# Denominators of the first attention half from f16 halves of q, the low half split between VectorE and GpSimd

## The chip, the cores and the metric

The kernel runs on one NeuronCore of a Trainium2 chip. The metric is the time of one execution on the device in microseconds (us), the median of several. TensorE multiplies matrices, VectorE and ScalarE do elementwise work, GpSimd does elementwise work more slowly, SyncE only issues DMAs. Each engine works through its own instruction queue in order and waits on semaphores where the code says so.

## The reference

The input is x, 8 images of 256 channels and 64 x 64 pixels. Two layers follow; this case touches only the first.

```
x = x + L0(gn(x));  x = x + L1(gn(x))        # gn: group norm over 32 groups
L0:  qkv = conv1x1(x)                        # 768 channels
     agg = grouped conv1x1(depthwise 5x5(qkv))
     ms  = concat(qkv, agg) as 64 heads of q, k, v with 8 channels each
     q, k = relu(q), relu(k)
     kv  = k^T [v, 1]                        # per head 8 x 9
     out = (q kv)[:, :8] / ((q kv)[:, 8] + 1e-15)
     return conv1x1(out)                     # 512 -> 256 channels
L1:  3x3 convolution with rounding to 10 mantissa bits, bias
```

The "direct heads" are the 32 heads whose q, k and v come straight from qkv. Their denominator, q times the sum of k over the pixels, is the value that this change computes in another way.

## The kernel before, in words

Three phases follow each other: `phase_direct` (0 to about 1235 us; normalisation, the projection to q, k, v, and the direct heads), `phase_conv` (the 5x5 convolution) and `phase_out` (the other 32 heads, the output, and layer 1). Only `phase_direct` is changed.

In `phase_direct` an image is cut into 8 chunks (`NCH`) of 512 pixels. The projection is six passes T = 0 to 5 over the 8 chunks. Passes 0 and 1 give k and v of the first half of the heads, 2 and 3 those of the second half, 4 and 5 give q, which ScalarE writes with Relu in f32 into `RF` (L380). Each pass is also copied by ScalarE (even chunks) and VectorE (odd chunks, L535) into a grid `G` of f32, and SyncE stores one grid of 2.3 MB per pass to DRAM (L242). After passes 1 and 4 come 9 groups of transposes and the sums of k^T v.

The images are software-pipelined. `body(b)` runs the passes of image b, and during its first 20 chunks (T = 0, 1 and half of 2; index i) each engine also runs `attend(b - 1, i)`, the attention of the image before it. For chunk s of that image, at i = 2s:

- TensorE `denominators(s)` (L790): for 4 tiles of 128 pixels and 2 halves of the heads, one f32 matmul with q as the weights (128 x 128) and `DF` (128 x 16, the mean of k, one column per head) as the moving operand, 8 matmuls per chunk. `den_full` is signalled at the end.
- VectorE `reciprocals(s)`: reads the bank into `dsum` (L572, gives `den_read`, for which the next chunk's denominators wait), then the reciprocal `rden` (L576).
- ScalarE `repeat_reciprocals(s)` (L411): spreads `rden` to `rdx`.
- TensorE `spread(s - 1)` (L807): 8 transposes of `rdx` into PSUM.
- VectorE `scale_q(s - 1)` (L582): q times the spread reciprocals into `qf`.

At odd i = 2s + 1 ScalarE makes the f16 high half of `qf` of chunk s - 1 (L418), GpSimd its low half (L333), TensorE multiplies the output of chunk s - 2 (`output`, 12 matmuls of 512 columns, from `d_qhl`), VectorE adds x to it (`add_x`, L590) in a buffer `XR[n % 2]`, and SyncE stores it (`store_o`, L254) and loads the next x into the same buffer (`load_xr`, L248). As there are two buffers, `load_xr(n + 2)` waits until `store_o(n)` has landed, and SyncE, in order, issues nothing else in that time: not the store of the next chunk, and not the store of a grid.

For the next image, during pass 5, ScalarE and GpSimd write the f16 high halves of x (L373, L340) and VectorE and GpSimd the low halves (L523, L344): `x_low` on VectorE, `split_x` on GpSimd. `stats` (L487) on VectorE reads the x of the image after that, as its DMA lands, in steps i = 4 to 19 of the next body.

Bodies 1 to 6 have all of this; body 7 has no next image, and the attention of the last image runs after the last body with no projection beside it (the tail).

`phase_out` computes its denominators already from f16 halves, with `matmul_pairs` (L116, L117, L118: high by high, low by high, high by low): 24 matmuls per chunk, of `o_QD` and `o_DM`.

Of the kernel before, what the change touches and what calls it, by code (L numbers as in the profile page):

```python
# [120 lines left out]
def phase_direct(nc, K):  # L121
# [4 lines left out]
    with ExitStack() as st:  # L126
# [17 lines left out]
        XR = [sb(f"XR{i}", [128, 2, CHUNK], f32) for i in range(2)]  # L144
        zero = sb("zero", [128, 1], f32)
# [17 lines left out]
        LINKS = 16  # L163
# [4 lines left out]
        const_in, const_done = signal("const_in", 4, 16), signal("const_done", 2)  # L168
# [18 lines left out]
        df_ready = signal("df_ready", 2)  # L187
# [39 lines left out]
        with nc.Block() as block:  # L227
# [81 lines left out]
            def _(pool):  # L309
# [16 lines left out]

                def attend(b, i):
                    n = i // 2 - 1
                    if i % 2 and 0 <= n < NCH:

                        for t in range(2):
                            pool.wait_ge(qh_done.sem, qh_done.at(b, 2 * n + t))
                            pool.tensor_tensor(A["qhl"][n % 2][:, t, 1, :], A["qf"][n % 2][:, t, :],  # L333
                                               A["qhl"][n % 2][:, t, 0, :], ALU.subtract).then_inc(ql_done.sem, 1)
# [23 lines left out]
            def _(act):  # L358
# [54 lines left out]

                def scaled_q_high(b, n):
                    act.wait_ge(o_full.sem, o_full.at(b, 2 * (n - 2) + 1))
                    for t in range(2):
                        act.wait_ge(qf_done.sem, qf_done.at(b, 2 * n + t))
                        act.activation(A["qhl"][n % 2][:, t, 0, :], A["qf"][n % 2][:, t, :], ACT.Copy)\  # L418
                            .then_inc(qh_done.sem, 1)
# [8 lines left out]
                def attend(b, i):  # L428
                    s = i // 2
                    if i % 2 == 0 and s < NCH:  # L430
                        repeat_reciprocals(b, s)
                    elif i % 2 and 1 <= s <= NCH:
                        scaled_q_high(b, s - 1)

                def body(act, b, attends, more):
# [27 lines left out]
                    for n in range(NCH):  # L463
                        write_grid(b, 5, n)
                        if more:
                            x_high(b + 1, n)
                        if n == 4:
                            copy_bdt(b, 1)
# [5 lines left out]
            def _(dve):  # L474
# [76 lines left out]
                def averages(b, t):  # L551
# [9 lines left out]
                    nc.vector.tensor_scalar(DF[:, t, :], K.headsel[:], KS[:, t, 1:2], None, ALU.mult)\  # L561
                        .then_inc(df_ready.sem, 1)
# [6 lines left out]
                def reciprocals(b, n):  # L569
# [6 lines left out]
                    nc.vector.reciprocal(A["rden"][n % 2][:], A["dsum"][n % 2][:]).then_inc(rd_done.sem, 1)  # L576

# [49 lines left out]
                def first(dve):  # L627
                    dve.wait_ge(const_in.sem, const_in.at(0, 3))
                    nc.vector.tensor_copy(K.id16[:], K.id32[:]).then_inc(const_done.sem, 1)
# [21 lines left out]
                def attend(b, i):  # L651
                    s = i // 2
                    if i % 2 == 0:
                        if s < NCH:
                            reciprocals(b, s)
                        if 1 <= s <= NCH:
# [4 lines left out]
                def body(dve, b, attends, more):  # L661
# [29 lines left out]
                    for n in range(NCH):  # L691
                        write_grid(b, 5, n)
                        if more:
                            x_low(b + 1, n, 0)
                    projection_low(b, 1)
# [6 lines left out]
            def _(pe):  # L702
# [75 lines left out]
                def denominators(b, n):  # L778
                    if n == 0:
                        pe.wait_ge(df_ready.sem, df_ready.at(b, 1))  # L780
                        pe.wait_ge(q_relu.sem, q_relu.at(b, 15))

                    if n == 0:
                        pe.wait_ge(tk_low.sem, tk_low.at(b, 2 * NG - 2))
                    else:
                        pe.wait_ge(den_read.sem, den_read.at(b, n - 1))
                    for p4 in range(4):
                        for t in range(2):
                            c = (p4 * 2 + t) * 16
                            ins = nc.tensor.matmul(ps(("den", n))[:, c:c + 16],  # L790
                                                   view(RF, t * NPIX + n * CHUNK + p4 * 128, (1, 128)), DF[:, t, :],
                                                   start=True, stop=True)
# [34 lines left out]
                def first(pe):  # L827
                    pe.wait_ge(const_done.sem, const_done.at(0, 1))
# [909 lines left out]
def build(nc, NB, xp, wqkvT, dwf, pwT, wpT, w1T, b1, ident, mask, hsel, zsel, out, scratch=None, upto=3):  # L1738
# [10 lines left out]
    with ExitStack() as st:  # L1749
# [5 lines left out]
        K.id16 = sb("id16", [128, 128], f16)  # L1755
# [57 lines left out]
```

## Time and profile before

| | before |
|---|---|
| median of 3 runs | 3234.88 us (3229.91 to 3242.64) |
| the profiled execution | 3240.34 us |
| its span in the trace | 3238.5 us |
| mean granted TensorE clock | 0.976 |
| TensorE matmul busy | 3032.7 us (94%) |
| VectorE busy | 1938.8 us (60%) |
| ScalarE busy | 1397.0 us (43%) |
| GpSimd busy | 1227.8 us (38%) |

Busy time is the time in which an engine executes; the granted clock is the share of the full 2.4 GHz that TensorE's clock had. In the rows below a time stamp is in us from the start of the span, the next number is the duration (from the first start to the last end, where a row merges several), and a bracket holds the idle time of the engine just before, with what ended it. The load of weights (PEld) runs ahead of the matmul (PE) that uses them. Chunks are counted from 0.

### The profile page before, as it was taken

The numbers are of one execution on the slowest core, as the hardware profiler recorded it, in microseconds if no ns is written. First come the engines' busy times: TensorE is split into PE (matmuls) and PEld (weight loads), VectorE is DVE, ScalarE is ACT, GpSimd is POOL, SyncE is SP. The second block draws the span as 40 slices with busy tenths as digits, with TensorE's granted clock in tenths as the row PEclk, the third lists the DMA queues.
The fourth block names the chain that finished last, engine by engine and source line by source line (L and its number), as shares of the span: only waits on it lengthen the run. The fifth ranks groups of instructions, "written<-read, shape, count | busy, mean of one in ns | idle before, by whom it ended". The sixth has DMA issues, their size and how long they took to land. (4 is left out here: it accounts for less than half of the span.)

```text
span 3238.5 us, 72707 instructions
## 1 busy us (share of the span) xinstructions
PE 3032.7 (94%) x28192; PEld 2068.9 (64%) x28192; DVE 1938.8 (60%) x3459; ACT 1397.0 (43%) x2097; POOL 1227.8 (38%) x850
## 2 busy tenths in 40 slices
PE   3999999989999996999999999999977999999999
PEld 1566665656556665888888888888853555555454
DVE  7665665757666553445445445445457788777773
ACT  2636454454636344555555555555412222222220
POOL 4133131404133115554454454454434443544430
PEclk9999999999999998999999999999978999999999
DMA  5574756666474548676676576676343433443331
GB/s 201 173 253 139 216 172 187 187 179 188 146 246 130 179 160 199 153 169 149 153 166 154 143 168 157 154 167 154 95 129 104 132 117 114 145 134 125 115 113 72
DMA packets 310029, 504.95 MB, mean 156 GB/s; under 512 B 20528, under 2 KB 203952, under 8 KB 297392
## 3 DMA queue, kind: packets, MB, share of 16 engines
q1 hardware_dynamic: 309680, 500.09, 54.4%
q8 instruction: 244, 4.00, 0.5%
q14 instruction: 105, 0.86, 0.1%
HBM read 277.06 MB, written 222.95 MB: 154 GB/s over the span
## 5 line engine op out<-in xcount | busy, mean ns | idle before, releaser
L1715 PE MATMUL bank<-o_XQ,o_w 128*128 128x512 f16 x2304 | 517.0, 383 | 4.0 <-POOL o_XQ L1352 4.0
L994 POOL TENSOR_TENSOR c_Xv<-c_Pv,c_Xv 128x1088 f16<-128x1088 f32 x128 | 275.7, 2187 | 540.6 <-ACT c_Xv L1012 540.6
L1715 PEld LDWEIGHTS bank<-o_XQ,o_w 128*128 128x128 f16 x2304 | 225.1, 98 | 273.2 <-issue 8.9
L116 PE MATMUL bank<-c_W5k,c_Xk 128*128 128x128 f16 x2048 | 353.5, 220 | 22.4 <-DVE c_Xk L1049 18.1
L116 PE MATMUL bank<-c_W5v,c_Xv 128*128 128x128 f16 x2048 | 351.1, 219 | 3.3 <-issue 3.3
L117 PE MATMUL bank<-c_W5k,c_Xk 128*128 128x128 f16 x2048 | 353.4, 220 | 0.0
L118 PE MATMUL bank<-c_W5k,c_Xk 128*128 128x128 f16 x2048 | 353.4, 220 | 0.0
L117 PE MATMUL bank<-c_W5v,c_Xv 128*128 128x128 f16 x2048 | 351.1, 219 | 0.0
L118 PE MATMUL bank<-c_W5v,c_Xv 128*128 128x128 f16 x2048 | 351.1, 219 | 0.0
L116 PE MATMUL bank<-d_XH,d_wqh 128*128 128x512 f16 x768 | 294.4, 383 | 31.9 <-DVE d_XL L523 12.0
L117 PE MATMUL bank<-d_XH,d_wql 128*128 128x512 f16 x768 | 294.1, 383 | 0.0
L118 PE MATMUL bank<-d_XL,d_wqh 128*128 128x512 f16 x768 | 293.6, 382 | 0.0
L333 POOL TENSOR_TENSOR d_qhl<-d_qf,d_qhl 128x512 f16<-128x512 f32 x128 | 145.7, 1160 | 365.3 <-ACT d_qhl L418 365.3
L340 POOL TENSOR_TENSOR d_XH<-d_X,d_zero 128x512 f16<-128x512 f32 x64 | 81.0, 1265 | 522.3 <-PE bank L118 505.9
L994 POOL TENSOR_TENSOR c_Xq<-c_Pq,c_Xq 128x1088 f16<-128x1088 f32 x128 | 275.7, 2190 | 0.0
L1332 POOL TENSOR_TENSOR o_qhl<-o_qf,o_qhl 128x512 f16<-128x512 f32 x128 | 146.6, 1166 | 288.0 <-ACT o_qhl L1402 288.0
L1069 DVE SCALAR_TENSOR_TENSOR c_Q<-bank,c_Q 128x512 f16<-128x512 f32 x128 | 88.6, 692 | 250.3 <-ACT c_Q L1030 250.3
L535 DVE COPY d_G<-bank 128x512 f32<-128x512 f32 x192 | 131.4, 685 | 158.8 <-PE bank L118 82.4
L1395 ACT ACTIVATE o_rdx<-o_rden 128x1024 f32<-128x1024 f32 x64 | 67.6, 1057 | 366.5 <-DVE o_rden L1542 366.5
L386 ACT ACTIVATE d_G<-bank 128x512 f32<-128x512 f32 x192 | 114.6, 598 | 250.5 <-PE bank L118 250.1
L116 PEld LDWEIGHTS bank<-c_W5k,c_Xk 128*128 128x128 f16 x2048 | 201.7, 98 | 23.2 <-issue 23.2
L1055 DVE SCALAR_TENSOR_TENSOR c_KT<-bank,c_KT 128x512 f16<-128x512 f32 x128 | 88.3, 690 | 200.2 <-ACT c_KT L1019 200.2
(180 smaller groups left out, 8119.1 us busy)
## 6 DMA issues: line engine op xcount, KB each, us to landing
grids<-d_G SPq DMA_DIRECT2D x48, 2312.0 KB, 11.4
c_Pk<-grids SPq DMA_DIRECT2D x32, 1156.0 KB, 8.1
c_Pv<-grids SPq DMA_DIRECT2D x32, 1156.0 KB, 13.4
c_Pq<-grids SPq DMA_DIRECT2D x32, 1156.0 KB, 17.5
d_X<-xp SPq DMA_DIRECT2D x32, 1024.0 KB, 13.5
d_XR<-xp SPq DMA_DIRECT2D x64, 512.0 KB, 4.2
x1a<-d_XR SPq DMA_DIRECT2D x64, 512.0 KB, 5.9
qconv<-c_Q SPq DMA_DIRECT2D x256, 128.0 KB, 6.5
```

The costliest lines, as they stand in the source:

```text
L116: nc.tensor.matmul(out, wh, mh, start=start, stop=False)
L117: nc.tensor.matmul(out, wl, mh, start=False, stop=False)
L118: return nc.tensor.matmul(out, wh, ml, start=False, stop=stop)
L333: pool.tensor_tensor(A["qhl"][n % 2][:, t, 1, :], A["qf"][n % 2][:, t, :], A["qhl"][n % 2][:, t, 0, :], ALU.subtract).then_inc(ql_done.sem, 1)
L340: pool.tensor_tensor(XH[:, 1, cols(n)], X[:, 1, cols(n)], view(zero, 0, (0, CHUNK)), ALU.add)\
L386: act.activation(view(G[T % 3], grid_offset(n), (GRID, 2), (GW, 16), (1, 16)), view(ps(("p", T, n)), 0, (256, 2), (16, 16), (1, 16)), ACT. ...
L535: nc.vector.tensor_copy(view(G[T % 3], grid_offset(n), (GRID, 2), (GW, 16), (1, 16)), view(ps(("p", T, n)), 0, (256, 2), (16, 16), (1, 16)))\
L994: pool.tensor_tensor(rows_of_blocks(kind, odd, i, 1), grid_rows(kind, odd, i), rows_of_blocks(kind, odd, i, 0), ALU.subtract).then_inc(spl ...
L1055: nc.vector.scalar_tensor_tensor(view(KT[m % 2], 512, (1, 512)), ps("k", m)[:], 0.0, view(KT[m % 2], 0, (1, 512)), ALU.max, ALU.subtract)\
L1069: nc.vector.scalar_tensor_tensor(view(Q16[odd], (2 * m * 2 + 1) * NBLK, *dims), view(ps("q", m), 0, (NBLK, 2), (1, NBLK)), 0.0, view(Q16[o ...
L1332: pool.tensor_tensor(A["qhl"][n % 2][:, t, 1, :], A["qf"][n % 2][:, t, :], A["qhl"][n % 2][:, t, 0, :], ALU.subtract).then_inc(ql_done.sem, 1)
L1715: ins = nc.tensor.matmul(ps(("c", i))[:], w1[:, tap * 2 + kt, mt * 128:(mt + 1) * 128], view(XQ[par], kt * PADW * PADW + (8 * n + tap // 3 ...
```

## The change

q of the direct heads is split into an f16 high half `RH` (ScalarE, two activations per chunk) and an f16 low half `RL` (two subtractions per chunk). `direct_q_high(0)` stands in pass 5 after chunk 2, `direct_q_high(1)` at step 0 of `attend`, and the one for chunk s + 1 at step 2s behind `repeat_reciprocals(s)`. The low half is made by VectorE for chunk 0 (in pass 5 after chunk 4), and for chunks 1 and 2 (at steps 0 and 2, between `reciprocals` and `scale_q`), and by GpSimd for chunks 3 to 7 (first thing in steps 4 to 12). `RH` has two buffers, `RL` one. `DF` is also split into two f16 halves `DM`, and `denominators` becomes 24 f16 matmuls that wait for the low half of their chunk. A constant that nothing read (`id16`) goes. The diff without the declarations:

```diff
@@ gpsimd
+                def direct_q_low(b, n):
+                    pool.wait_ge(den_full.sem, den_full.at(b, n - 1))
+                    for t in range(2):
+                        pool.wait_ge(rs_high.sem, rs_high.at(b, 2 * n + t))
+                        pool.tensor_tensor(RL[:, t, :], RF[:, t, cols(n)], RH[n % 2][:, t, :],
+                                           ALU.subtract).then_inc(rs_low.sem, 1)
                 def attend(b, i):
                     n = i // 2 - 1
+                    if i % 2 == 0 and 3 <= i // 2 + 1 < NCH:
+                        direct_q_low(b, i // 2 + 1)
                     if i % 2 and 0 <= n < NCH:
@@ scalar
+                def direct_q_high(b, n):
+                    act.wait_ge(den_full.sem, den_full.at(b, n - 2))
+                    act.wait_ge(q_relu.sem, q_relu.at(b, NCH + n))
+                    for t in range(2):
+                        act.activation(RH[n % 2][:, t, :], RF[:, t, cols(n)], ACT.Copy).then_inc(rs_high.sem, 1)
                 def attend(b, i):
                     s = i // 2
+                    if i == 0:
+                        direct_q_high(b, 1)
                     if i % 2 == 0 and s < NCH:
                         repeat_reciprocals(b, s)
+                    if i % 2 == 0 and 2 <= s + 1 < NCH:
+                        direct_q_high(b, s + 1)
                     elif i % 2 and 1 <= s <= NCH:
                         scaled_q_high(b, s - 1)
@@ scalar, pass 5
+                        if n == 2:
+                            direct_q_high(b, 0)
@@ vector, averages
-                    nc.vector.tensor_scalar(DF[:, t, :], K.headsel[:], KS[:, t, 1:2], None, ALU.mult)\
-                        .then_inc(df_ready.sem, 1)
+                    link(nc.vector.tensor_scalar(DF[:, t, :], K.headsel[:], KS[:, t, 1:2], None, ALU.mult))
+                    link(nc.vector.tensor_copy(DM[:, t, 0, :], DF[:, t, :]))
+                    nc.vector.tensor_tensor(DM[:, t, 1, :], DF[:, t, :], DM[:, t, 0, :], ALU.subtract)\
+                        .then_inc(dm_ready.sem, 1)
@@ vector
+                def direct_q_low(b, n):
+                    dve.wait_ge(den_full.sem, den_full.at(b, n - 1))
+                    for t in range(2):
+                        dve.wait_ge(rs_high.sem, rs_high.at(b, 2 * n + t))
+                        nc.vector.tensor_tensor(RL[:, t, :], RF[:, t, cols(n)], RH[n % 2][:, t, :], ALU.subtract)\
+                            .then_inc(rs_low.sem, 1)
@@ vector, attend
                         if s < NCH:
                             reciprocals(b, s)
+                        if s < 2:
+                            direct_q_low(b, s + 1)
                         if 1 <= s <= NCH:
                             scale_q(b, s - 1)
@@ vector, pass 5
+                        if n == 4:
+                            direct_q_low(b, 0)
@@ tensor
                 def denominators(b, n):
                     if n == 0:
-                        pe.wait_ge(df_ready.sem, df_ready.at(b, 1))
-                        pe.wait_ge(q_relu.sem, q_relu.at(b, 15))
-                    if n == 0:
+                        pe.wait_ge(dm_ready.sem, dm_ready.at(b, 1))
                         pe.wait_ge(tk_low.sem, tk_low.at(b, 2 * NG - 2))
                     else:
                         pe.wait_ge(den_read.sem, den_read.at(b, n - 1))
+                    pe.wait_ge(rs_low.sem, rs_low.at(b, 2 * n + 1))
                     for p4 in range(4):
                         for t in range(2):
                             c = (p4 * 2 + t) * 16
-                            ins = nc.tensor.matmul(ps(("den", n))[:, c:c + 16],
-                                                   view(RF, t * NPIX + n * CHUNK + p4 * 128, (1, 128)), DF[:, t, :],
-                                                   start=True, stop=True)
+                            q = [v[:, t, p4 * 128:(p4 + 1) * 128] for v in (RH[n % 2], RL)]
+                            ins = matmul_pairs(nc, ps(("den", n))[:, c:c + 16], q, (DM[:, t, 0, :], DM[:, t, 1, :]), True, True)
                     ins.then_inc(den_full.sem, 1)
```

## Rows read from the trace of the kernel before

**Rows 1.** Groups of instructions by line, 0 to 1225 us: busy, mean ns, idle before, releasers.
```profile
L790 PE MATMUL bank<-d_DF,d_RF 128*128 128x16 f32 x1024 | 121.1, 260 | 0.7 <-DVE d_dsum L572 0.4 <-issue 0.3
L116 PE MATMUL bank<-d_qhl,d_WE 128*128 128x512 f16 x256 | 99.8, 390 | 11.6 <-DVE d_XR L590 10.7 <-POOL d_qhl L333 1.0
L590 DVE SCALAR_TENSOR_TENSOR d_XR<-bank,d_XR 128x512 f32<-128x512 f32 x126 | 83.9, 687 | 89.5 <-DMA d_XR<-xp 67.1 <-PE bank L118 21.9
```

**Rows 2.** Timeline, weight loads, around the denominators of chunk 2, body 2.
```profile
316.17 1.97 PEld L790 LDWEIGHTS bank<-d_DF,d_RF 128*128 128x128 f32 x16
317.97 0.94 PEld L807 LDWEIGHTS bank<-id,d_rdx 128*128 128x128 f32 x8
```

**Rows 3.** Timeline, matmuls, first f16 denominator matmul of a chunk in phase_out and what follows.
```profile
2602.07 0.17 PE L116 MATMUL bank<-o_DM,o_QD 128*128 128x16 f16 x1
...
2602.67 1.07 PE L1673 MATMUL bank<-id,o_rdx 128*128 128x128 f32 x8
```

**Rows 4.** Timeline of SyncE's DMA issues in body 2.
```profile
307.04 0.54 SPq L242 DMA_DIRECT2D grids<-d_G  x1
...
325.57 0.40 SPq L254 DMA_DIRECT2D x1a<-d_XR  x1
...
342.93 3.39 SPq L254 DMA_DIRECT2D x1a<-d_XR  x1
356.26 0.37 SPq L248 DMA_DIRECT2D d_XR<-xp  x1
```

**Rows 5.** Timeline in body 2: waits for transfers, and TensorE's longest wait.
```profile
322.91 0.69 DVE L487 BATCH_NORM_STATS2 d_stat<-d_X 128x6 f32<-128x512 f32 x1 [2.14 <-DMA d_X<-xp]
...
360.60 1.29 DVE L590 SCALAR_TENSOR_TENSOR d_XR<-bank,d_XR 128x512 f32<-128x512 f32 x2 [7.47 <-DMA d_XR<-xp]
361.44 0.38 PE L116 MATMUL bank<-d_qhl,d_WE 128*128 128x512 f16 x1 [2.04 <-DVE d_XR L590]
```

**Rows 6.** Timeline of VectorE, end of pass 5 and start of body 2.
```profile
303.13 0.68 DVE L535 COPY d_G<-bank 128x512 f32<-128x512 f32 x1
303.73 2.48 DVE L523 TENSOR_TENSOR d_XL<-d_X,d_XH 128x512 f16<-128x512 f32 x2
306.14 0.68 DVE L535 COPY d_G<-bank 128x512 f32<-128x512 f32 x1
306.74 0.92 DVE L523 TENSOR_TENSOR d_XL<-d_X,d_XH 128x512 f16<-128x512 f32 x1
...
308.87 0.29 DVE L572 TENSOR_SCALAR d_dsum<-bank 128x128 f32<-128x128 f32 x1 [0.88 <-PE bank L790]
```

**Rows 7.** Timeline of VectorE, ScalarE and GpSimd, chunk 4 of body 2.
```profile
333.85 0.29 DVE L572 TENSOR_SCALAR d_dsum<-bank 128x128 f32<-128x128 f32 x1 [1.70 <-PE bank L790]
334.18 0.95 DVE L576 RECIPROCAL d_rden<-d_dsum 128x128 f32<-128x128 f32 x1
335.05 1.31 DVE L582 SCALAR_TENSOR_TENSOR d_qf<-d_RF,d_KS,bank 128x512 f32<-128x512 f32 x2
...
341.64 0.29 DVE L572 TENSOR_SCALAR d_dsum<-bank 128x128 f32<-128x128 f32 x1 [1.69 <-PE bank L790]
...
335.16 1.06 ACT L411 ACTIVATE d_rdx<-d_rden 128x1024 f32<-128x1024 f32 x1 [2.40 <-DVE d_rden L576]
336.14 1.15 ACT L418 ACTIVATE d_qhl<-d_qf 128x512 f16<-128x512 f32 x2
...
336.85 2.28 POOL L333 TENSOR_TENSOR d_qhl<-d_qf,d_qhl 128x512 f16<-128x512 f32 x2 [5.51 <-ACT d_qhl L418]
```

**Rows 8.** Stretches behind that wait: length, busy PE, PEld, DVE, ACT, POOL, clock, DMA, GB/s.
```profile
363.00:366.00 3.00, 3.00 (x9) 1.10 (x8) 3.00 (x5) 2.10 (x3) 0.65 (x1) 0.53 0.94 268
```

**Rows 9.** Timeline of TensorE in the tail, denominators of chunks 6 and 7.
```profile
1205.53 1.85 PE L790 MATMUL bank<-d_DF,d_RF 128*128 128x16 f32 x16
...
1210.73 1.85 PE L790 MATMUL bank<-d_DF,d_RF 128*128 128x16 f32 x16
```

**Rows 10.** Timeline of GpSimd at the start of body 2, its last low half of x.
```profile
314.22 1.16 POOL L344 TENSOR_TENSOR d_XL<-d_X,d_XH 128x512 f16<-128x512 f32 x1
```

More of the change, by code:

```diff
@@ L144, in phase_direct @@
         XR = [sb(f"XR{i}", [128, 2, CHUNK], f32) for i in range(2)]
+        RH = [sb(f"RH{i}", [128, 2, CHUNK], f16) for i in range(2)]
+        RL = sb("RL", [128, 2, CHUNK], f16)
+        DM = sb("DM", [128, 2, 2, 16], f16)
         zero = sb("zero", [128, 1], f32)
@@ L162, in phase_direct @@
         GN_BANK = 3
-        LINKS = 16
+        LINKS = 20
         wp = sb("wp", [128, 2, 256], f32)
@@ L167, in phase_direct @@
         zeroed = signal("zeroed", 6)
-        const_in, const_done = signal("const_in", 4, 16), signal("const_done", 2)
+        const_in, const_done = signal("const_in", 4, 16), signal("const_done", 1)
         taps_in, pad_zeroed, pad_chain = signal("taps_in", 2, 16), signal("pad_zeroed", 2), signal("pad_chain", 1)
@@ L186, in phase_direct @@
         we_full, we_high, we_low = signal("we_full", 2), signal("we_high", 2), signal("we_low", 2)
-        df_ready = signal("df_ready", 2)
+        dm_ready = signal("dm_ready", 2)
+        rs_high, rs_low = signal("rs_high", 16), signal("rs_low", 16)
         den_full, den_read, rd_done, rx_done = (signal(n, NCH) for n in ("den_full", "den_read", "rd_done", "rx_done"))
@@ L628, in first @@
                     dve.wait_ge(const_in.sem, const_in.at(0, 3))
-                    nc.vector.tensor_copy(K.id16[:], K.id32[:]).then_inc(const_done.sem, 1)
                     nc.vector.tensor_scalar(K.gavg[:], K.mask8[:], 1.0 / D, None, ALU.mult).then_inc(const_done.sem, 1)
@@ L827, in first @@
                 def first(pe):
-                    pe.wait_ge(const_done.sem, const_done.at(0, 1))
+                    pe.wait_ge(const_done.sem, const_done.at(0, 0))
                     pe.wait_ge(w_low.sem, w_low.at(0, 1))
@@ L1754, in build @@
         K.id32 = sb("id32", [128, 128], f32)
-        K.id16 = sb("id16", [128, 128], f16)
         K.mask8 = sb("mask8", [128, 128], f32)
```

## The prediction

> **What bounds the kernel now.** I read the page for the shares of the engines, then the groups by line over the first phase, since the change touches nothing behind it, then the timelines of body 2 and of the tail. TensorE is busy nearly all the time, and the f32 denominators look like a gift: 1024 matmul records, which is 64 chunks of 8 matmuls in 2 records each [rows 1]. The same rows show a second bound. In the whole phase VectorE waited 67.1 us for x to arrive in `XR`, and TensorE waited 10.7 us for the additions that follow [rows 1]. The reader is to see in body 2 where this happens. SyncE stores chunk 0 of the output at 325.57 and chunk 2 at 342.93, and issues the load for chunk 4 only at 356.26, when that second store has landed behind a grid of 2.3 MB; VectorE had waited 7.47 us when it adds chunk 4 at 360.60, and TensorE 2.04 us when it goes on at 361.44 [rows 4, 5]. From the first store to this addition it is 35.0 us of stores and loads in one queue, in which nothing waits for TensorE. So in a body the work up to this point is held by a transfer chain, and what is behind it (outputs 5 to 7, the rest of the passes) has no denominators left in it, as those of chunk 7 are issued ahead of the wait.
>
> **What the change removes.** Weight loads of one chunk's f32 denominators start at 316.17, those of the spread behind it at 317.97: 1.80 us of TensorE per chunk [rows 2]. The f16 form runs in phase_out, 24 matmuls from 2602.07 to the next kind at 2602.67: 0.60 us [rows 3]. That is 1.20 us less per chunk, 9.6 us per image, 77 us for 64 chunks, if TensorE were the bound everywhere.
>
> **What it adds.** ScalarE: 16 activations per image of the kind whose pair takes 1.15 us [rows 7], 9.2 us. GpSimd: 5 pairs of subtractions at 2.28 us [rows 7], 11.4 us. VectorE: 3 pairs, each 0.92 us an operation alone and 2.41 us a pair where GpSimd works beside it (303.73 to 306.14) [rows 6]. Four small operations per image for `DM` behind `averages`; VectorE waits there for ScalarE's first chunk of the pass, so I cost them at nothing, and at 0.5 us per half if that idle time were gone.
>
> **Chunks 3 to 7 inside a body.** The new chain is: dsum, rden, rdx, then the high half of the next chunk, its low half on GpSimd, its denominators. From the dsum at 333.85 to the pair of activations behind rdx at 336.14 it is 2.29 us, 0.71 more until GpSimd can begin, 2.28 for its pair [rows 7]: 5.3 us. With 0.6 for the matmuls and 0.2 to 0.3 of hand-overs a turn of this loop takes at least 6.2 us. TensorE's turn is now 7.79 us (333.85 to 341.64) [rows 7] and would be 6.59. The loop fits, with 0.4 us to spare, and these chunks gain 1.20 us each up to the transfer chain.
>
> **The start of an image.** Here VectorE is the bound, and the change puts three pairs into its queue. In pass 5 the pair for chunk 0 goes ahead of the grid copy at 303.13: that copy moves to 305.5, and TensorE's first projection of the next body, which waits for it, from 305.58 to about 306.3. The copy at 306.14 moves to 308.6 [rows 6], and with it SyncE's store of the grid at 307.04 [rows 4] and the loads of x queued behind it, all by 2.4 us. VectorE then reaches dsum(0) at about 311 and not 308.87. rden ends at 312.2, and the pair for chunk 1, beside GpSimd whose split of x lasts past 314.22 now and later then [rows 10], ends at 314.6. Denominators(1) wait for it; TensorE has had only the projections of chunks 1 and 2 and is idle for 3 to 4 us. Next, dsum(1) at 315.6, rden, rdx, high half of chunk 2 (2.3 + 0.7 us as above) and VectorE's pair (1.8 us, alone): 320.4. scale_q(0) is queued behind that pair, 1.2 us [rows 7]; then high and low half of the scaled q, 3.0 us: output(0) starts near 324 and ends near 326.6. With the additions the store of chunk 0 leaves SyncE at 327.5 to 328.5 in place of 325.57. Were the start hidden completely, this store would still not leave much earlier: VectorE's queue holds `stats` ahead of the addition, and that waited for x until 322.91 [rows 5], on a transfer that the late grid store has pushed back. So the bounds of this term are 0 and, with the rule below, 4.5 us per image; I take 2.4, the delay of the grid copy, for bodies 2, 3, 4 and 6.
>
> A pair of operations with two SBUF inputs on VectorE beside GpSimd takes 2.41 us and not 1.84 [rows 6]: they slow each other, but partly. The Trainium skill (SBUF — State Buffer, "SBUF: two separate sides") says that the shared port pair is an exclusive lock, held for a whole instruction, and that the loser blocks fully. By that each of my subtractions would wait out one of GpSimd's, about 0.9 + 1.1 = 2.0 us each, and the two pairs at the start would cost 3.2 us more per image. The trace does not bear that out in this place.
>
> **The sum.** Bodies 2, 3, 4, 6: the chain of transfers starts 2.4 us later and keeps its 35.0 us; the gain of chunks 3 to 7 becomes a longer wait in the place of the 2.04 us. +9.6 us. Body 5 shows no wait of TensorE at this place, and about 1 us of slack: +1.4. Body 1 has not the pause between loop turns that hides part of the delay, and reaches output(0) 4.7 us late, less the same slack: +3.7. Body 7 loads no x, and its transfers are not the bound: 4.7 us late at output(0), then 5 x 1.20 back, -1.3. Tail: a turn is 5.20 us (1205.53 to 1210.73) [rows 9], all TensorE. Without 1.20 it would be 4.0, but the loop of 6.2 takes its place: +1.0 for four turns, +0.7 at the start, -1.2 in the last chunk: +3.5. Together +16.9 us. A clock term comes on top: after the wait of 2.04 us TensorE ran at a granted clock of 0.53 for 3 us [rows 5, 8], the 1.2 GHz level, which cost 1.4 us. The new waits (3 to 4 us at each start, 2 us per turn in the tail) can cost the same again, 0 to 2 us per image; mostly other waits absorb it. I take 2 us in all. Sum +19 us against the profiled execution: 3240.3 + 19 = 3259. That execution lies 5.5 us above the median of the runs shown, so for the median 3234.9 + 19 = 3254 us.
>
> **Rivals.**
> 1. *The start is hidden, the chain of transfers still binds.* For it: ScalarE and GpSimd have idle time, and the pause between loop turns takes 1.5 us. Against: three pairs stand in VectorE's own queue ahead of what others wait for. Bodies 1 to 6 then change by 0 to +1 each, body 7 by -6, the tail by +3.5: 3232 to 3240 us.
> 2. *The gain reaches the end (the other side).* The place is the load for chunk 4. If the chain of transfers is not fixed but shrinks as its stores are issued sooner, each body keeps its 5 x 1.20 us less the late start: 7 bodies by 1.3 to 6 us, 9 to 42 us less, with the tail +3.5: 3196 to 3229 us. It decides as soon as the 7.47 us of waiting is less than the gain ahead of it. Against: the 35 us pass in landings, which TensorE doesn't touch. Body 7 alone can show it.
> 3. *The clock falls.* Idle TensorE at every start and in every turn of the tail, with projections at half rate behind each: 3 us per body and 6 in the tail on top of my sum: about 3278 us.
> 4. *It doesn't do what it says:* 24 weight loads not hidden behind matmuls of 16 columns. For chunks already running that way the trace has 0.60 us [rows 3], so I give it next to nothing.
>
> **How the numbers follow.** My case 0.55, rival 1 0.22, rival 2 0.10, rival 3 0.13. About 0.5%, 16 us, is what a measurement can tell from no change. My case spreads by some 10 us around 3254, so 3 in 5 of it is slower by over 16 us (0.33), the rest the same (0.22); with rival 3 slower is 0.46, with rival 1 and a little of rival 2 the same is 0.45, faster 0.09. The range goes from the low end of rival 1, 3230, to 3275, which takes in most of rival 3.
>
> **What the profile after would show.** The denominators' group at about 0.6 us per chunk, and TensorE's busy time down by some 75 us with no shorter span. The first dsum of bodies 2 to 6 about 2 us later against pass 5, denominators(1) released by VectorE's subtraction, SyncE's first store 2 to 3 us later, and 33 to 37 us from it to the addition of chunk 4; TensorE's wait for `XR` near 5 us per body where it was 2. In body 7 turns of 6.6 us, in the tail of 6.2. I am wrong if the wait for `XR` does not grow, if turns in the tail stay at 5.2 us, or if the dsum of chunk 1 comes no later than before.

## The result, and the profile after

The changed kernel takes 3263.88 us in the median of four runs (3262.63 to 3266.22), the kernel before 3237.72 us beside it: a ratio of 1.0084, 95% interval 1.0061 to 1.0107. It is slower by 26 us, or 0.84%. Forecast were 3254 us, in a range from 3230 to 3275. The profiled executions lie 24.0 us apart in their spans. The four runs of the kernel before lie a little high: beside the experiments below its median is 3231.3 to 3233.5 us, in 14 to 25 runs each, so the loss may be nearer 31 us.

The page of the kernel after, busy time of each engine:

```profile
span 3262.5 us, 74174 instructions
PE 2984.3 (91%) x28704; PEld 1996.0 (61%) x28704; DVE 2000.6 (61%) x3538; ACT 1460.8 (45%) x2225; POOL 1326.9 (41%) x930
```

TensorE is busy 48.4 us less and the span is longer: what was saved became waiting. The table places the difference. It was made from the timelines of TensorE: a body is counted from the last sum of k^T v of the second half of the heads in one image to the same matmul of the next, the tail from there to the first matmul of `phase_conv`, and `phase_conv` to the first denominator of `phase_out`.

| us | before | after | difference | forecast |
|---|---|---|---|---|
| body 1 | 141.6 | 145.3 | +3.7 | +3.7 |
| bodies 2, 3, 4, 6 | 588.5 | 592.8 | +4.3 | +9.6 |
| body 5 | 142.5 | 150.0 | +7.5 | +1.4 |
| body 7 | 139.5 | 139.2 | -0.3 | -1.3 |
| tail | 78.2 | 81.1 | +2.9 | +3.5 |
| phase_conv | 1156.1 | 1163.9 | +7.8 | 0 |
| phase_out | 840.9 | 839.3 | -1.6 | 0 |

Two more profiled executions with the same code in this place (e3 and e8 below) have 145.1 and 144.0 us as the mean of bodies 1 to 6, where this one of before has 145.4 and the kernel after 148.0. A difference of 1 us a body is within what executions of one kernel scatter. Their tails are 80.8 and 76.1 us, where this one of before has 78.2.

The groups of the kernel after by line over its first phase (busy, mean ns of one, idle time before and who ended it); they answer to [rows 1]:

```profile
L116 PE MATMUL bank<-d_XH,d_wqh 128*128 128x512 f16 x768 | 298.6, 389 | 43.4 <-DVE d_G L562 30.8 <-ACT d_G L400 6.7 <-DVE d_XL L550 5.8
L116 PE MATMUL bank<-d_qhl,d_WE 128*128 128x512 f16 x256 | 102.1, 399 | 29.2 <-DVE d_XR L627 22.9 <-POOL d_qhl L347 6.3
L627 DVE SCALAR_TENSOR_TENSOR d_XR<-bank,d_XR 128x512 f32<-128x512 f32 x128 | 85.4, 688 | 116.7 <-DMA d_XR<-xp 91.2 <-PE bank L118 25.2
L116 PE MATMUL bank<-d_DM,d_RH 128*128 128x16 f16 x512 | 45.1, 170 | 41.5 <-DVE d_RL L612 27.7 <-POOL d_RL L336 13.8
```

VectorE's wait for x went from 71.0 to 91.2 us (the 67.1 of [rows 1] leaves out the last two of the 128 additions, which lie behind 1225 us), TensorE's wait for `XR` from 10.7 to 22.9, and the low half of q holds TensorE for another 41.5. The timelines of body 2 show how. TensorE first (start, duration, what runs, idle time before; "x8" merges eight), then two turns of the tail and the two loop turns of `phase_conv`:

```profile
310.37 0.40 PE L116 MATMUL bank<-d_XH,d_wqh 128*128 128x512 f16 x1 [2.83 <-DVE d_G L562]
318.35 0.18 PE L116 MATMUL bank<-d_DM,d_RH 128*128 128x16 f16 x1 [1.91 <-DVE d_RL L612]
...
337.93 0.17 PE L116 MATMUL bank<-d_DM,d_RH 128*128 128x16 f16 x1
338.54 1.07 PE L844 MATMUL bank<-id,d_rdx 128*128 128x128 f32 x8
...
367.93 0.38 PE L116 MATMUL bank<-d_qhl,d_WE 128*128 128x512 f16 x1 [2.57 <-DVE d_XR L627]
...
1218.48 0.17 PE L116 MATMUL bank<-d_DM,d_RH 128*128 128x16 f16 x1 [1.32 <-POOL d_RL L336]
1224.72 0.17 PE L116 MATMUL bank<-d_DM,d_RH 128*128 128x16 f16 x1 [1.33 <-POOL d_RL L336]
...
1551.31 0.23 PE L116 MATMUL bank<-c_W5k,c_Xk 128*128 128x128 f16 x1 [2.20 <-issue]
1554.21 0.29 PE L118 MATMUL bank<-c_W5k,c_Xk 128*128 128x128 f16 x1 [2.29 <-issue]
1554.30 0.31 PE L116 MATMUL bank<-c_W5k,c_Xk 128*128 128x128 f16 x1
1554.40 0.31 PE L117 MATMUL bank<-c_W5k,c_Xk 128*128 128x128 f16 x1
...
1838.97 0.29 PE L118 MATMUL bank<-c_W5k,c_Xk 128*128 128x128 f16 x1 [3.11 <-issue]
```

The denominators take 0.61 us a chunk (337.93 to 338.54). The reader is to see that the waits sit at the start of the body (310.37, 318.35), where before there was only this one, and behind the load of x (367.93):

```profile
305.58 0.39 PE L116 MATMUL bank<-d_XH,d_wqh 128*128 128x512 f16 x1 [1.53 <-DVE d_XL L523]
```

VectorE of the kernel after in the same body, with the end of pass 5 ahead of it:

```profile
303.61 0.68 DVE L562 COPY d_G<-bank 128x512 f32<-128x512 f32 x1
...
306.62 3.09 DVE L612 TENSOR_TENSOR d_RL<-d_RF,d_RH 128x512 f16<-128x512 f32 x2
309.64 0.68 DVE L562 COPY d_G<-bank 128x512 f32<-128x512 f32 x1
...
314.42 0.27 DVE L601 TENSOR_SCALAR d_dsum<-bank 128x128 f32<-128x128 f32 x1
...
315.60 2.69 DVE L612 TENSOR_TENSOR d_RL<-d_RF,d_RH 128x512 f16<-128x512 f32 x2
...
322.24 1.29 DVE L612 TENSOR_TENSOR d_RL<-d_RF,d_RH 128x512 f16<-128x512 f32 x2 [1.72 <-ACT d_RH L433]
...
338.72 0.29 DVE L601 TENSOR_SCALAR d_dsum<-bank 128x128 f32<-128x128 f32 x1 [0.59 <-PE bank L118]
...
345.41 0.29 DVE L601 TENSOR_SCALAR d_dsum<-bank 128x128 f32<-128x128 f32 x1 [0.59 <-PE bank L118]
...
367.09 1.29 DVE L627 SCALAR_TENSOR_TENSOR d_XR<-bank,d_XR 128x512 f32<-128x512 f32 x2 [7.98 <-DMA d_XR<-xp]
```

The pair for chunk 0 (306.62) holds the grid copy at 309.64, for which TensorE waits until 310.37. A turn of the chunks behind is 6.69 us (338.72 to 345.41), 7.79 before [rows 7]. SyncE's issues, which answer to [rows 4]:

```profile
313.55 0.54 SPq L246 DMA_DIRECT2D grids<-d_G  x1
...
330.86 0.40 SPq L258 DMA_DIRECT2D x1a<-d_XR  x1
...
351.21 3.19 SPq L258 DMA_DIRECT2D x1a<-d_XR  x1
362.82 0.37 SPq L252 DMA_DIRECT2D d_XR<-xp  x1
```

From the first store (330.86) to the addition of chunk 4 (367.09) it is 36.2 us, 35.0 in the same body before. Over bodies 1 to 6 this distance has a mean of 34.8 us (32.8 to 36.2), and of 35.0 before (32.6 to 36.8). The chain of transfers didn't shrink although TensorE beside it needed less; it began later. The first store leaves 34.6 to 34.9 us into each of bodies 2 to 6, before at 32.3 to 32.8. The traces show where the chain really begins: with SyncE's store of the grid ahead of it (313.55, before 307.04). That one leaves 17.3 us into each of bodies 2 to 7, before 14.3, and in every run below 14.3 where VectorE has no pair in pass 5. Output store 0 lands 24.3 to 25.7 us behind it in bodies 2 to 6 of all runs, whether it was issued early or late.

### The profile page after: what moved, and what is told of

Its sections match the earlier page's. It is cut to its first block and busy times, and to the rows that moved or that the text cites. A ratio compares the mean times of both kernels' runs of the same rounds, so it can differ in the third digit from the quotient of the medians.

```text
span 3262.5 us, 74174 instructions
## 1 busy us (share of the span) xinstructions
PE 2984.3 (91%) x28704; PEld 1996.0 (61%) x28704; DVE 2000.6 (61%) x3538; ACT 1460.8 (45%) x2225; POOL 1326.9 (41%) x930
## 6 DMA issues: line engine op xcount, KB each, us to landing
c_Pv<-grids SPq DMA_DIRECT2D x32, 1156.0 KB, 13.4
```

## The experiments

Each time stands beside the median of the kernel before that was measured with it.

**e1: is the low half's work the whole cost?** The kernel after with the high half of q alone; the low half of q is left out of the denominators, and with it all subtractions and a third of the matmuls.

```diff
-    direct_q_low(b, ...)                     # GpSimd's and VectorE's, everywhere
-    pe.wait_ge(rs_low.sem, rs_low.at(b, 2 * n + 1))
+    pe.wait_ge(rs_high.sem, rs_high.at(b, 2 * n + 1))
-    ins = matmul_pairs(..., q, (DM[:, t, 0, :], DM[:, t, 1, :]), True, True)
+    nc.tensor.matmul(..., q_high, DM[:, t, 0, :], start=True, stop=False)
+    ins = nc.tensor.matmul(..., q_high, DM[:, t, 1, :], start=False, stop=True)
```

> The changed kernel without the low half of q (that part of the denominator is left out): no subtraction on VectorE or GpSimd, 16 f16 matmuls per chunk that wait for ScalarE's high half alone. Theory A (the start of each image is late because of VectorE's three pairs of subtractions, and the transfer chain from the first store to the addition of chunk 4 holds the rest): first store of a body back at 33 us from the end of the second pair of passes, where the change has 35.4; 35 us from there to the addition of chunk 4, as before; bodies 1 to 6 within 1 us of the kernel before, TensorE's wait for XR about 5 us each, although it has 1.4 us less per chunk to do; body 7 some 10 us shorter, the tail 4 to 6 us shorter: 3218 to 3235 us in all, with up to 8 us more if phase_conv is longer as in the changed kernel. Rival B (TensorE is the bound, the waits of the change hide it): all 64 chunks gain, about 3150 us. Rival C (ScalarE's high halves make the start late): bodies as in the changed kernel, about 3250 us.

Measured: 3235.80 against 3233.50 us, ratio 1.0005 (0.9994 to 1.0017). Groups of e1, first phase:

```profile
L116 PE MATMUL bank<-d_qhl,d_WE 128*128 128x512 f16 x256 | 102.8, 401 | 52.1 <-DVE d_XR L625 46.0 <-POOL d_qhl L345 5.2
L625 DVE SCALAR_TENSOR_TENSOR d_XR<-bank,d_XR 128x512 f32<-128x512 f32 x128 | 83.4, 686 | 135.1 <-DMA d_XR<-xp 125.4 <-PE bank L118 9.0
```

With all the cost of the subtractions gone and more than the whole gain kept, the kernel is no faster than before. Bodies 1 to 6 are 144.7 us on average (145.4 before), and TensorE's wait for `XR` has grown from 10.7 to 46.0. Body 7, which loads no x of a next image, shows a gain: 132.7 for 139.5, where I had expected 10 us. The tail is 1.6 us shorter, where I had expected 4 to 6; `phase_conv` is 4.6 us longer.

**e2: what do the new waits cost alone?** The kernel after, with all its halves and waits, but the f32 matmuls of before in place of the f16 ones.

```diff
-    ins = matmul_pairs(nc, ps(("den", n))[:, c:c + 16], q, (DM[:, t, 0, :], DM[:, t, 1, :]), True, True)
+    ins = nc.tensor.matmul(ps(("den", n))[:, c:c + 16], view(RF, t * NPIX + n * CHUNK + p4 * 128, (1, 128)), DF[:, t, :], start=True, stop=True)
```

> The changed kernel with all its halves and waits, but the old 8 f32 matmuls per chunk: what the halves cost by themselves. Theory A: the start is late as in the changed kernel and by about 1.2 us per chunk more in the first two, so bodies 1 to 6 are 4 to 5 us longer than before, body 7 some 7 us longer, the tail's turn 7.4 us and the tail 13 us longer: about 3285 us. If the f16 matmuls themselves or the longer code made the change slow, this is near the kernel before, 3235 to 3245 us.

Measured: 3290.91 against 3233.50 us, ratio 1.0187 (1.0167 to 1.0206). So the halves and their waits cost 57 us, and the f16 matmuls give back 27 of the 77 that they save. Here no wait for x over 4 us is left in any body: TensorE's own work, with the late start, fills it. From the first store to the addition of chunk 4 it is only 30.7 to 32.5 us in bodies 2 to 6, as that store leaves 36.6 to 38.1 us into the body; from the grid's store to the addition it is 52.1 us on average, in the kernel before 53.5, after 52.6, and in e1, e4, e8 and e10 51.6 to 52.2. So the stretch that holds is the one from the grid's store on, and not 35 us from the first store. Bodies 1 to 6 together take 893.1 us and 888.1 in the kernel after: of 6 x 8 x 1.20 = 58 us that the f16 matmuls save, 5 arrive, and then the chain of transfers binds. Body 7 and the tail give 22 (148.4 + 93.9 against 139.2 + 81.1).

**e4: f32 for the first three chunks.** Chunks 0 to 2 keep the f32 matmuls, chunks 3 to 7 take the halves, GpSimd makes all low halves, and VectorE has none in its queue.

```diff
-    if i == 0: direct_q_high(b, 1)            # and the calls of pass 5, and VectorE's direct_q_low
-    if i % 2 == 0 and 2 <= s + 1 < NCH:
+    if i % 2 == 0 and 3 <= s + 1 < NCH:
         direct_q_high(b, s + 1)
+    if n >= 3: pe.wait_ge(rs_low.sem, rs_low.at(b, 2 * (n - 3) + 1))
+    if n < 3:  ins = nc.tensor.matmul(..., DF[:, t, :], ...)      # f32, as before
```

> f32 matmuls as before for chunks 0 to 2, halves and f16 matmuls as in the change for chunks 3 to 7: VectorE gets none of the subtractions. Theory A: the start is back (first store at 33 us), bodies 1 to 6 within 1 us of the kernel before, since the transfer chain absorbs 4 x 1.2 us; body 7 some 6 us shorter, tail turns of 6.2 us, 3.5 us longer: 3230 to 3236 us, up to 8 us more if phase_conv is longer. Rival B (the gain reaches the end once the start is in time): 1.2 us for each of 35 chunks, 42 us less, about 3197 us. Rival C (GpSimd's pairs slow the rest): bodies still 2 us longer than before, about 3250 us.

Measured: 3235.80 against 3233.50 us, ratio 1.0011 (1.0001 to 1.0020). The late start is gone: the first store leaves 32.5 to 33.4 us into bodies 2 to 6. The gain of the five other chunks still doesn't arrive: bodies 1 to 6 are 145.1 us (145.4 before), body 7 is 134.0, 5.5 less, near its 5 x 1.20. TensorE's wait for `XR` is 25.8 us.

**e10: f32 for chunk 0 alone.** This takes VectorE's pair out of pass 5 and leaves those for chunks 1 and 2.

```diff
-    if n == 2: direct_q_high(b, 0)            # ScalarE, pass 5
-    if n == 4: direct_q_low(b, 0)             # VectorE, pass 5
+    if n >= 1: pe.wait_ge(rs_low.sem, rs_low.at(b, 2 * (n - 1) + 1))
+    if n < 1:  ins = nc.tensor.matmul(..., DF[:, t, :], ...)      # f32, as before
```

> The changed kernel with an f32 matmul for chunk 0 alone: VectorE keeps the pairs for chunks 1 and 2, and loses the one in pass 5 that pushes back its grid copies and with them the store of the grid and the loads of x. If that pair is most of the late start: first store of a body near 33.5 us from the end of the second pair of passes (35.4 in the changed kernel, 32.8 before), bodies 1 to 6 about 146 us, 3246 to 3254 us. If the wait of denominators(1) and (2) for VectorE is most of it: first store at 34.5 or later, 3256 to 3262 us.

Measured: 3239.04 against 3232.68 us, ratio 1.0019 (1.0008 to 1.0029). The 3246 to 3254 us that I had thought of were too slow. The span is 25.2 us shorter than that of the kernel after (3237.2 for 3262.5); against the kernel before measured beside each, 6 us are left of 26. Bodies 1 to 6 are 4.1 us shorter each than in the kernel after, as short as those of e8 (143.9 and 144.0 us), and the first store leaves after 32.5 to 32.9 us again. VectorE in e10, the pair for chunk 1:

```profile
309.35 2.19 DVE L610 TENSOR_TENSOR d_RL<-d_RF,d_RH 128x512 f16<-128x512 f32 x2
```

It starts 17.0 us into the body, in the kernel after 19.3 (315.60). The grid's store leaves 14.3 us into each body again. The two pairs that e10 keeps in VectorE's queue cost the first store of bodies 2 to 6 nothing that can be seen; there the pair in pass 5 makes the late start. In bodies 1 and 7 they still cost it 1.8 and 2.5 us (31.9 us into both, before 30.1 and 29.4).

**e5, e6, e7: the chain of transfers taken away.** In all three `add_x` writes its sum into `RF`, in the columns of the chunk, where q is no longer needed, and the store reads it there. The buffer `XR[n % 2]` is then free once the addition has read it, and `load_xr(n + 2)` waits for that addition and not for the landing of a store. e5 is the kernel before with this, e6 the kernel after, e7 is e4.

```diff
     def load_xr(b, n):
-        sp.wait_ge(xr_out[n % 2].sem, xr_out[n % 2].at(b, n // 2 - 1))
+        sp.wait_ge(o_done.sem, o_done.at(b, 2 * (n - 2) + 1))
     def store_o(b, n):
-        ... XR[n % 2][:])
+        ... RF[:, :, cols(n)])
     def add_x(b, n):
-        nc.vector.scalar_tensor_tensor(XR[n % 2][:, mt, :], ...
+        nc.vector.scalar_tensor_tensor(RF[:, mt, cols(n)], ...
     # ScalarE, passes 4 and 5, ahead of writing RF:
+        act.wait_ge(xr_out.sem, xr_out.at(b, -1))
```

> The kernel before, with one thing changed: add_x writes the output into the place of q of the same chunk in RF, which is no longer needed, and the store reads it there. A load of x into XR then waits for VectorE's addition two chunks back and no longer for a store to land, so the transfer chain is cut. Theory A (SyncE's order of stores and loads holds each body up to chunk 4): VectorE's waits for XR nearly vanish (67 us before), bodies 1 to 6 fall from 145.4 us on average to about 141.5, near the two that had no wait of TensorE, body 7 and the tail unchanged: 20 to 25 us less, about 3212 us. Rival F (the bandwidth of the transfers binds, not their order): the loads come as late as before, at most 5 us less, 3228 to 3234 us.

> The changed kernel with the same cut of the chain. Theory A: the late start (output of chunk 0 some 4.7 us late) is now repaid by 5 x 1.2 us behind it, so bodies 1 to 6 are 140 to 141.5 us (148.1 in the changed kernel), body 7 about 139, the tail as in the changed kernel: 3218 to 3226 us, about 40 us below the changed kernel but not below the kernel before with the same cut. Rival F: 3255 to 3264 us.

> f32 matmuls for chunks 0 to 2, f16 from chunk 3, and the cut of the chain. Theory A: start in time and the gain kept: bodies 1 to 6 about 135.5 us (145.1 with the chain), body 7 134 us, tail 80 us: 3175 to 3185 us, clearly below both kernels. Rival F: 3225 to 3235 us. Rival G (GpSimd's and ScalarE's loop of 6.2 us or VectorE binds once the chain is gone): 139 us bodies, about 3200 us.

Measured against 3231.28 us: e5 3214.44, ratio 0.9951 (0.9934 to 0.9967); e6 3219.99, 0.9963 (0.9949 to 0.9977); e7 3183.06, 0.9852 (0.9835 to 0.9868). Groups of e5, then of e7:

```profile
L116 PE MATMUL bank<-d_qhl,d_WE 128*128 128x512 f16 x256 | 97.6, 381 | 1.0 <-POOL d_qhl L332 1.0
L590 DVE SCALAR_TENSOR_TENSOR d_RF<-bank,d_XR 128x512 f32<-128x512 f32 x128 | 87.6, 688 | 44.2 <-PE bank L118 43.1 <-DMA d_XR<-xp 0.7
```

```profile
L116 PE MATMUL bank<-d_qhl,d_WE 128*128 128x512 f16 x256 | 98.3, 384 | 3.1 <-POOL d_qhl L346 3.1
L623 DVE SCALAR_TENSOR_TENSOR d_RF<-bank,d_XR 128x512 f32<-128x512 f32 x128 | 87.1, 689 | 47.6 <-PE bank L118 43.4 <-DMA d_XR<-xp 3.7
```

VectorE's wait for x falls from 67.1 us to 0.7 and 3.7. SyncE of e7 in body 2, each store and the load behind it:

```profile
329.49 0.91 SPq L258 DMA_DIRECT2D x1a<-d_RF  x1
330.60 1.07 SPq L252 DMA_DIRECT2D d_XR<-xp  x1
336.18 0.40 SPq L258 DMA_DIRECT2D x1a<-d_RF  x1
336.77 0.37 SPq L252 DMA_DIRECT2D d_XR<-xp  x1
342.87 0.40 SPq L258 DMA_DIRECT2D x1a<-d_RF  x1
```

Loads leave 0.6 us to 1.1 us behind the start of a store, and stores follow at the 6.7 us of TensorE's turn. The gain that e4 could not realise now arrives: from e5 to e7 bodies 1 to 6 go from 851.2 to 819.8 us, 5.2 us each of 5 x 1.20 = 6.0. The same chain removed from the kernel after (e6) brings less: its bodies are only 1.5 us shorter than those of e5, since it has the late start, and 3.7 us longer than those of e7, though e7 has three f32 chunks more, 3.6 us of TensorE. So the halves of the first three chunks cost some 7 us a body once no chain covers them. e7 beats both kernels.

**e9: e7 with f32 denominators in the last image.** There the loop through ScalarE and GpSimd is the longest thing.

```diff
-    if n >= 3: pe.wait_ge(rs_low.sem, ...)
+    if n >= 3 and not last(b): pe.wait_ge(rs_low.sem, ...)
-    if n < 3:
+    if n < 3 or last(b):
```

> The hybrid with the cut chain (3183 us), and f32 matmuls for all chunks of the last image, whose attention runs in the tail with nothing beside it. Theory A (in the tail the loop of dsum, rden, rdx, high half, low half sets a turn of 6.2 us where TensorE alone needs 5.2): turns of 5.2 us again, the tail 76 us instead of 79.8, 3178 to 3181 us. Rival: the extra turn time is hidden by the stores at the end, no change.

Measured: 3182.49 against 3232.68 us, ratio 0.9842 (0.9826 to 0.9858). The last four turns of the tail are 5.20 us again, for 6.22 to 6.44 in e7, as was expected. The tail goes from 79.8 to 77.5 us, too little to tell e9 from e7 by the times.

**e3, e8: does the place of `phase_conv` in TensorE's code matter?** The kernel before with matmuls of 16 columns that nobody reads, at the start of TensorE's work, where it waits for its first data: 546 in e3, 192 in e8. 

```diff
+    for _ in range(546):    # 192 in e8
+        nc.tensor.matmul(bank[0][:, 0:16], wqh[:, 0, 0:128], wqh[:, 0, 0:16], start=True, stop=True)
```

> The kernel before with 546 matmuls of 16 columns more at TensorE's very start, where it waits for the first image: as many instructions as the change adds to TensorE's program. In the changed kernel phase_conv took 7.7 us longer, with a second wait for issue (2.3 and 3.1 us) behind each of TensorE's two loop turns. Theory D (that comes from where the loop stands in TensorE's instruction stream): the same second wait appears, phase_conv is 5 to 8 us longer, 3241 to 3246 us. Rival E (it comes from something else in the change, such as the place of buffers or DMA timing): phase_conv as before within 1 us, 3235 to 3238 us.

> The kernel before with 192 matmuls of 16 columns more where TensorE waits at its start: the change adds 192 matmuls with their weight loads to TensorE's program (3 copies of the attention x 8 chunks x 8), and these 5 us lie in 10 us of idle time, unlike the 546 of the run before, which were 4.6 us too many there. Theory D (a second wait for issue behind each turn of TensorE's loop in phase_conv comes from where the loop stands in the instruction stream): phase_conv 5 to 8 us longer, 3240 us. Rival E (it does not): phase_conv as before within 1 us, 3231 to 3236 us.

Measured: e3 3240.51 against 3233.50 us, ratio 1.0021 (1.0009 to 1.0032); e8 3235.36 against 3231.28, 1.0009 (0.9997 to 1.0020). 192 is what the change adds to TensorE's program. In e3 the padding ran until 31.4 us and held the first work back by 4.6 us, which can be most of its 7, and `phase_conv` took 1156.3 us as before: taken alone, this spoke against the idea. In e8 it took 1164.0, and its first loop turn looks like that of the kernel after. TensorE at this turn, of the kernel before and of e8:

```profile
1534.28 0.23 PE L116 MATMUL bank<-c_W5k,c_Xk 128*128 128x128 f16 x1 [2.14 <-issue]
1534.35 0.22 PE L117 MATMUL bank<-c_W5k,c_Xk 128*128 128x128 f16 x1
1534.40 0.22 PE L118 MATMUL bank<-c_W5k,c_Xk 128*128 128x128 f16 x1
```

```profile
1523.33 0.23 PE L116 MATMUL bank<-c_W5k,c_Xk 128*128 128x128 f16 x1 [2.31 <-issue]
1526.11 0.29 PE L116 MATMUL bank<-c_W5k,c_Xk 128*128 128x128 f16 x1 [1.78 <-issue]
```

The kernel before has one wait per turn; e8 has a second one, a few matmuls behind the first. The phase took 1163.5 to 1164 us in the three kernels with a second wait over 1.7 us in both turns (after, e6, e8), 1161.0 in e10 (1.75 and 1.00 us), and 1154 to 1158 in those without one. e1 is an exception, 1160.7 with none: its trace has waits for issue of 1.13, 1.12 and 0.86 us instead, each some 60 us behind a turn or the phase's start, 3.1 of its 4.6 us. The code of this phase is the same in all of them; only what stands ahead of it in TensorE's stream differs. Each of these is one execution. That padding far ahead of the phase can bring the second wait is shown by e8; that the place in the stream is what decides is the nearest reading and not shown by itself, as e3 has more padding and no such wait. Which places are bad is open.

## Why the prediction was right, and where it was not

**The saving (right).** 1.20 us a chunk was forecast, and 0.61 us for a chunk was measured for the 0.60 taken from [rows 3].

**The gain is lost in the transfer chain (right, and shown).** First store to addition of chunk 4 stayed at 34.8 us. The start of the chain was put one link too late: it is the grid's store and not the first store of the output, as e2 shows. e1 and e4 keep the chain and get nothing measurable in bodies 1 to 6 (its mean length is 33.9 and 33.8 us there, 33.9 in e8); e7 removes it and gets 5.2 of 6.0 us. The reading in the prediction that nothing in the chain waits for TensorE is what these runs bear out, but for body 1 of the kernel after and for e2, where the store of chunk 1 leaves at the end of its addition. Rival 1, the hidden start, falls with the first store, which leaves 2.2 us later in a body. Rival 2, the gain that reaches the end, falls with e1, in which the gain is at its largest. It is true in body 7 alone, as its text said, and there only of a variant with a punctual start (e4, -5.5 us).

**TensorE's wait for `XR` (half right).** 5 us a body was forecast, and 22.9 us in all, 3.8 for each of bodies 1 to 6, was measured. The longest in body 2 is 2.57 us at 367.93, where 2.04 stood before [rows 5]: part of the wait moved to other places, such as the low half of q and the start of the body.

**The late start (right in kind, its term too small).** The first store was forecast at 327.5 to 328.5 for 325.57, and moved by 2.2 us against its body in bodies 2 to 6, 4.6 in body 1 and 5.2 in body 7, where 4.7 was forecast. But what counts in bodies 2 to 6 is the grid's store, which the prediction moved by 2.4 us and took as the term: it moved by 3.0. Against e10, which lacks only the halves of chunk 0 in pass 5 and their f16 matmuls, a body is 4.1 us longer: these 3.0 us and 1 us of a chain that was longer in this one execution (52.6 for 51.6 in bodies 2 to 6). e10 shows that the halves in pass 5 do it, and the grid copy that starts at the end of VectorE's pair (309.64) that it is the pair and not ScalarE's part. The cause was given as three pairs in VectorE's queue; in bodies 2 to 6 two of them cost little. At denominators(1) TensorE was to be idle for 3 to 4 us and was for 1.9 or 3.3; its first projection, put 0.7 us later, came 1.3 later.

**Body 5 and the equal share (wrong).** Body 5 was put at +1.4 us because TensorE did not wait there in the trace of before; it took +7.5. Bodies 3, 4 and 6 were put at +2.4 each and took +1.1, 0.0 and +0.2. The chain's length scatters by 4 us between bodies of one execution of before and by 3.4 of after, and I had read the slack of body 5 from one draw: in e3 and e8, with the same code, body 5 is 144.4 and 145.1 us and not 142.5. Bodies 1 to 6 together came out at +15.5 for +14.7; their parts did not. That the sum fits so well is luck in part: against e3 and e8 bodies 1 to 6 of the kernel after are 17.7 and 24.3 us longer.

**The price of a subtraction (wrong term).** A pair beside GpSimd was put at 2.41 us, and a pair alone at 1.84. Measured: 3.09 and 2.69 us beside GpSimd in the kernel after, 2.19 in e10 where only part lies beside it, 1.29 alone. The 0.92 us of [rows 6] that I took for "alone" was itself partly beside GpSimd. GpSimd in the same stretch, with VectorE beside it or not:

```profile
306.12 1.48 POOL L354 TENSOR_TENSOR d_XH<-d_X,d_zero 128x512 f16<-128x512 f32 x1
307.68 1.48 POOL L358 TENSOR_TENSOR d_XL<-d_X,d_XH 128x512 f16<-128x512 f32 x1
...
315.15 1.03 POOL L354 TENSOR_TENSOR d_XH<-d_X,d_zero 128x512 f16<-128x512 f32 x1
...
319.26 1.16 POOL L358 TENSOR_TENSOR d_XL<-d_X,d_XH 128x512 f16<-128x512 f32 x1
```

Alone VectorE needs 0.64 us an operation and GpSimd 1.03 or 1.16; together each takes about 1.5 (3.09 / 2 and 1.48). The Trainium skill (SBUF — State Buffer, "SBUF: two separate sides") says that the shared port pair is held for a whole instruction and that the other engine is blocked meanwhile. I had weighed this with the wrong 0.92, got 2.0 us, and said that the trace did not bear it out. With the durations alone it would give 0.64 + 1.03 to 1.16, an estimate of 1.7 to 1.8 us by that page, and the runs show 1.5: the trace agrees with its direction, that each engine holds the other up, and not with all of its size. As VectorE's busy time this term is small: +1.0 us an image for the two contended pairs, and -0.6 for the one alone. But the pair in pass 5 stands ahead of the grid copy, and its 3.0 us are the 3.0 us by which the grid's store leaves late.

**The loop and the tail (right).** A turn in the tail is 6.24 us (1218.48 to 1224.72), forecast 6.2, for 5.20 [rows 9], with TensorE released by GpSimd's subtraction. The tail lost 2.9 us for a forecast of 3.5, though this sum alone proves little, as with the code of before it is 76.1, 78.2 and 80.8 us in three executions. Body 7 gained 0.3 for 1.3.

**The clock (not as forecast in place or size; its price is open).** Stretches of the kernel after (length, busy PE, PEld, DVE, ACT, POOL, granted clock, DMA, GB/s), the first at the start of body 2, the second behind the second wait in `phase_conv`:

```profile
310.00:315.00 5.00, 4.63 (x37) 2.19 (x38) 4.96 (x8) 1.63 (x3) 4.84 (x4) 0.66 0.07 22
...
1554.20:1557.40 3.20, 3.19 (x31) 3.19 (x32) 0.00 (x0) 0.00 (x0) 0.00 (x0) 0.50 0.21 49
```

At the start of body 2 TensorE had waited 2.83 us and then ran 5 us at 0.66, 1.7 us lost, where the clock was full before. In bodies 3 and 4 it fell near the same place, in bodies 1, 5, 6 and 7 only behind the next wait, of 3.3 us at denominators(1). Summed over bodies 1 to 7, the granted clock cost 28.9 us of TensorE's full speed in the kernel after and 6.8 before, 13.6 of the 28.9 in the first 35 us of the bodies, where before it cost nothing. The prediction had 2 us in all, and 0 to 2 an image. The mean of the 768 leading projections went from 383 ns to 389, and in e7, with no late start, it is 383 again. How much of this reached the time no run shows: in bodies 1 to 6 the wait for `XR` can absorb it, as forecast; in e6, where that wait is gone, it is part of the 7 us (its mean is 389 too). It is also a large part of why TensorE's busy time fell by 48.4 us and not by the 75 that were forecast: the denominators alone went from 121.1 to 48.4 us, and the projections, the output and the spread grew from 786.6 to 805.5. Rival 3, which let the clock add 3 us a body and 6 in the tail, did not come on top of the sum: the bodies spent 3.2 us each more below full speed, but bodies 1 to 7 took 15.2 us more for 13.4 without a clock term, and in the last turns of the tail the clock stayed full (1.00 from 1212 to 1242).

**`phase_conv` (missed).** The prediction said that the change touches nothing behind the first phase, and read none of it. It costs 7.8 of the 24.0 us: the second issue waits of 2.29 and 3.11 us, and behind the first of them matmuls of 128 columns that start 0.107 us apart and not 0.055, from 1554.21 to 1559.84, at the 1.2 GHz level (0.50). That is half of 5.6 us more, 8.2 in all. Without it the difference of the spans is 16.2, next to the 16.9 us of the prediction's sum without its clock term; given the scatter above, a match this close is luck in part.

## What to carry to other kernels

A faster engine gains only up to the next transfer chain that it doesn't drive. Such a chain is seen as an in-order DMA queue in which a load waits for the landing of a store, with an addition behind it that ends on the load in every stage; measure its length in the trace and ask whether the edit shortens it. Here e1 shows that saving still more of TensorE's time did not help, and e5 that a few changed lines, which let the load wait for the reader and not for the store, were worth 17 us and made the other saving worth 31 more.

New work belongs where its engine waits, and not ahead of a copy for which the bounding engine waits: one pair of subtractions in pass 5 cost 20 to 25 us (e10), while f32 for one chunk costs 1.2 us an image. And when the length of a program changes, compare the phases that the edit doesn't touch, too.

## What the runs showed of the hardware that I had not expected

- VectorE's f32 subtraction to f16 of 128x512 takes 0.64 us alone and 1.5 beside GpSimd's, whose own grows from 1.03 or 1.16 to 1.48. A duration read while the other engine works is not a duration alone.
- TensorE's stream can stop for 1.8 to 3.1 us a few matmuls behind a loop turn, in addition to the 2.1 to 2.6 at the turn itself, and this changes with code far ahead: with 192 matmuls added at the very start of the kernel before, `phase_conv` took 7.9 us more (1164.0 for 1156.1), with 546 only 0.2, in one execution each.
- The store and load chain of one queue has a length that scatters between 32.6 and 36.8 us in one execution, and its mean between 33.9 and 35.0 in three executions with the same code. A slack read from one such stage says little.
